# Query rows turned by crossbar DMA, raw correlation, loops written out, and an earlier symmetric addition

## The diff under test

- Query rows: the normalised rows are split into two f16 halves by ScalarE and GpSimd, and both halves are turned by DMA; four f32 transposes on TensorE and VectorE's remainder out of PSUM go.
- Raw correlation: the correlation is summed over queries that are not centred, straight from the projection's banks (a high half by ScalarE, a low half by VectorE). Row and column means are taken out of the 128 by 128 result once, in the second key batch.
- The query's norm and variance go by the key stage's forms: square on ScalarE, one sum on VectorE, variance terms on GpSimd.
- All loops of tiles and batches are written out.
- In the key stage the symmetric addition stands ahead of the moments and the low halves in VectorE's step, no longer between its two halves of statistics.

```diff
                 def query_proj(i, k, half):
-                    pe.wait_ge(q_lo, i + 1)
...
+                    pe.wait_ge(q_th[k], query_turned(i))
+                    wait(pe, q_qcl, 2 * i + half - 3)
...
                 def query_step(i, k):
...
-                    if has(i + 1):
-                        query_turn(i + 1, 1 - k)
                     query_proj(i, k, 0)
...
                 # VectorE
                 def query_step(i, k):
-                    either(query_moments, key_moments, i + 2, k)
+                    if has(i - 1):
+                        query_sum_squares(i - 1, 1 - k)
+                    either(query_affine, key_affine, i + 2, k)
+                    if has(i - 1):
+                        query_invert_norm(i - 1, 1 - k)
+                    either(query_moments, key_moments, i + 3, 1 - k)
                     if has(i - 1):
                         query_hats(i - 1, 1 - k)
-                    either(query_affine, key_affine, i + 2, k)
-                    if has(i - 1):
-                        query_centre(i - 1, 1 - k)
-                    if has(i + 1):
-                        query_rest(i + 1, 1 - k)
+                        query_q_low(i - 1, 1 - k)
+                        query_invert(i - 1, 1 - k)
                     query_stats(i, k, 0)
-                    if has(i - 1):
-                        query_invert(i - 1, 1 - k)
                     query_stats(i, k, 1)
...
+                def query_q_low(i, k):
+                    for half in range(2):
+                        at = slice(half * HW, half * HW + HW)
+                        nc.vector.tensor_tensor(qcl[:, k, at], Q_PR[(2 * k + half) % 4][:, :], qch[:, k, at], ALU.subtract).then_inc(q_qcl, 1)
...
+                def query_turn(i, k):
+                    wait(sp, q_proj, 2 * i - 2)
+                    sp.wait_ge(q_hi, i + 1)
+                    sp.dma_start_transpose(out=xTh[:, k, :, :], in_=xhh[:, k, :]).then_inc(q_th[k], 16)
+                    sp.wait_ge(q_lo, i + 1)
+                    sp.dma_start_transpose(out=xTl[:, k, :, :], in_=xhl[:, k, :]).then_inc(q_th[k], 16)
...
                 # VectorE, key stage
                 def batch(b):
...
+                        if b == 1 and t < 2:
+                            less_columns(t)
...
                             key_invert_root(b, t - 1)
...
+                        if t in (3, 4) and there(b, t - KT):
+                            key_symmetric(b - 1, t - 3)
                         if there(b, t + 3):
                             key_moments(b, t + 3)
                         if there(b, t - 1):
...
                         key_stats(b, t, 0)
-                        if t in (3, 4) and there(b, t - KT):
-                            key_symmetric(b - 1, t - 3)
...
                         key_stats(b, t, 1)
```

More of the change, by code:

```diff
@@ L142, in wait @@
         def wait(eng, s, v):
-            if isinstance(v, int) and v <= 0:
+            if v <= 0:
                 return
@@ L220, in head_stats, with sum_terms, variance_terms @@
             return last
[L222 to L234, removed]
-            link(nc.gpsimd.tensor_tensor(dm, dm, dm, ALU.mult))
[L236 to L244, removed]
+        def sum_terms(par, n):
+            return hb[0:n, par, :, :].rearrange("p h (e k) -> p h e k", e=2)[:, :, :, 0:3:2]
+        def variance_terms(link, par, n, c_den, half_unit):
+            dm, m2, num, den = rsm[0:n, par, :], rsm[0:n, 2 + par, :], rsm[0:n, 4 + par, :], rsm[0:n, 6 + par, :]
+            nc.gpsimd.tensor_tensor(m2, hb[0:n, par, :, 2], hb[0:n, par, :, 5], ALU.add)
+            link(nc.gpsimd.tensor_tensor(dm, hb[0:n, par, :, 1], hb[0:n, par, :, 4], ALU.subtract))
+            link(nc.gpsimd.tensor_tensor(dm, dm, dm, ALU.mult))
+            link(nc.gpsimd.tensor_scalar(dm, dm, float(D // 4), None, ALU.mult))
+            link(nc.gpsimd.tensor_tensor(m2, m2, dm, ALU.add))
+            nc.gpsimd.tensor_scalar(num, m2, col(C_NUM, n), 1.0, ALU.mult, ALU.min)
+            return nc.gpsimd.tensor_scalar(den, m2, col(c_den, n), half_unit, ALU.mult, ALU.add)
         def spread(v, n, heads):
@@ L253, in rows, with over_tiles, query_turned @@
         def rows(i):
-            return slice(i * P, i * P + P) if isinstance(i, int) else bass.ds(i * P, P)
-        def over_tiles(eng, first, last, head, tail, step):
-            for i in range(first, first + head):
+            return slice(i * P, i * P + P)
+        def over_tiles(first, last, step):
+            for i in range(first, last + 1):
                 step(i, i % 2)
[L260 to L265, removed]
+        def query_turned(i):
+            return 32 * (i // 2 + 1)
         def has(i):
-            return not isinstance(i, int) or 0 <= i < QT
+            return 0 <= i < QT
         def either(query, key, i, k):
@@ L301, in build @@
         assert cv.at == at_free
-        q_qcq, q_turned = sem("q_qcq"), sem("q_turned")
-        q_cent1 = sem("q_cent1")
         q_ld = [sem("q_ld0"), sem("q_ld1")]
[L305 to L308, removed]
+        q_th = [sem("q_th0"), sem("q_th1")]
+        (q_bn, q_mv, q_std, q_rinv, q_aff, q_xhat, q_acc, q_hi, q_lo, q_proj, q_stats, q_sq, q_ss, q_nrm, q_rc, q_hat,
+         q_qch, q_qcl, q_qcq, q_tr, q_trc, q_fc, q_part, q_parts, q_rden, q_r) = (sem("q_" + n) for n in (
+             "bn mv std rinv aff xhat acc hi lo proj stats sq ss nrm rc hat "
+             "qch qcl qcq tr trc fc part parts rden r").split())
+        corr_dve, corr_pe, corr_pool = sem("corr_dve"), sem("corr_pe"), sem("corr_pool")
+        COPIED, ADDED, LESS_COLUMNS, ROW_SUMS, ROW_MEANS, CORR_NORM = (1, 2), (3, 4), (5, 8), (6, 9), (7, 10), 11
+        TURNED, COLUMN_SUMS = (1, 2), (3, 4)
+        CENTRED, NO_DIAGONAL, SQUARED = (1, 4), (2, 5), (3, 6)
         XT, Q_PR, TR, FC = banks[0], banks[1:5], banks[5], banks[6:8]
@@ L346, in at_seam, with over_batches @@
         def at_seam(T):
-            return isinstance(T, int) and T < 2
+            return T < 2
         LASTQ = (QT - 1) % 2
-        def over_batches(eng, batch):
-            batch(0)
-            with eng.Fori(1, NB - 1) as b:
+        def over_batches(batch):
+            for b in range(NB):
                 batch(b)
-            batch(NB - 1)
         def there(b, t):
-            return not isinstance(b, int) or 0 <= b * KT + t < NKT
+            return 0 <= b * KT + t < NKT
         def one(b):
-            return slice(b, b + 1) if isinstance(b, int) else bass.ds(b, 1)
+            return slice(b, b + 1)
         cv.at = after_msb
@@ L474, in _ @@
                 sp.dma_start(f_last3[0:P - 1, :], f_last_row.partition_broadcast(P - 1)).then_inc(ld_f, 16)
-                def query_step(i, k):
[L478 to L482, removed]
+                def query_turn(i, k):
[4 more added lines that the diff above has]
+                    sp.dma_start_transpose(out=xTl[:, k, :, :], in_=xhl[:, k, :]).then_inc(q_th[k], 16)
+                def query_step(i, k):
+                    if i >= 2:
+                        sp.wait_ge(q_xhat, i - 1)
+                        sp.dma_start(xin[:, k, :], xf[rows(i), :]).then_inc(q_ld[k], 16)
+                        query_turn(i - 2, k)
+                over_tiles(0, QT - 1, query_step)
                 def key_turn(b, t):
@@ L509, in key_batch @@
                             key_turn(b, t - 2)
-                for b in range(NB):
-                    key_batch(b)
+                over_batches(key_batch)
                 key_turn(NB - 1, KT - 2)
                 key_turn(NB - 1, KT - 1)
-                sp.wait_ge(q_fev, 6)
                 for t in (KT - 2, KT - 1):
@@ L531, in query_sum_rows, with query_low @@
                     nc.gpsimd.tensor_tensor(acc_q[:, :], acc_q[:, :], xh[:, k, :], ALU.add).then_inc(q_acc, 1)
+                def query_low(i, k):
+                    pool.wait_ge(q_hi, i + 1)
+                    wait(pool, q_th[k], query_turned(i - 2))
+                    nc.gpsimd.tensor_tensor(xhl[:, k, :], xh[:, k, :], xhh[:, k, :], ALU.subtract).then_inc(q_lo, 1)
                 def query_parts(i, k):
-                    pool.wait_ge(q_ss, i + 1)
+                    pool.wait_ge(q_stats, i + 1)
                     wait(pool, q_r, i - 1)
-                    ratio_parts(chain(pool, q_part, i * 2), k, P).then_inc(q_parts, 1)
+                    variance_terms(chain(pool, q_part, i * 4), k, P, C_DENQ, 0.5 / QR_SCALE).then_inc(q_parts, 1)
                 def query_ratio(i, k):
                     pool.wait_ge(q_rden, i + 1)
-                    dst = qr[:, i, :] if isinstance(i, int) else qr[:, bass.ds(i, 1), :].rearrange("p a h -> p (a h)")
+                    dst = qr[:, i, :]
                     nc.gpsimd.tensor_tensor(dst, rsm[:, 4 + k, :], rsm[:, 6 + k, :], ALU.mult).then_inc(q_r, 1)
[L543 to L546, removed]
                 def key_low(b, t):
@@ L644, in _ @@
                 pool.partition_all_reduce(col(WMAX), col(WMAXP), P, RMAX).then_inc(w_all, 1)
```

(131 more changed lines are left out.)

215 lines of the change are left out of this document (87 added, 128 removed).

## What the kernel has to compute

```python
f_q, f_k, f_v = (proj(q), proj(k), proj(v))          # layer norm, then @ w_in.T, 8 heads of 128
cosine_sim = dots / (qn[..., :, None] * kn[..., None, :])
q_centered = f_q - f_q.mean(-1, keepdims=True)
q_ratio = 2.0 * jnp.minimum(q_var, 1.0) / (q_var + 1.0)     # q_var over the 128 of a head, ddof=1
feat_corr = jnp.einsum('hnd,hne->hde', q_flat, q_flat) / q_flat.shape[1]   # q_flat: q_centered by head
feat_corr = feat_corr * (1.0 - jnp.eye(D))
decorr_scale = jnp.exp(-5.0 * norm(feat_corr) / (D * D))
mixed = cw * cosine_sim + vw * cosine_sim * decorr_scale + ww * var_component
out = jnp.einsum('hqnm,hqmd->hqnd', mixed, f_v)              # k and v are the same context
```

## The kernel as it stood

| what | value |
|---|---|
| profiled execution | 1835.74 us, span 1834.0 us |
| busy over the span: TensorE, VectorE, ScalarE, GpSimd | 95%, 80%, 63%, 71% |
| 46 us of the query stage (138 to 184): TensorE, VectorE, ScalarE, GpSimd | 42.85, 42.48, 30.70, 23.79 us |
| 400 us of the key stage (600 to 1000): the same | 390.26, 334.43, 273.45, 341.56 us |
| TensorE clock granted | 0.85 and 0.89 in the first two slices of 46 us, 1.00 in most after that |

### Profiler output for the unedited kernel

The page is one execution under the profiler, slowest core; times in us unless marked ns, Lnnn a source line. Parts: engine busy times, 40 slices in busy tenths (PEclk is TensorE's granted clock), DMA queues, the critical chain, the costliest instruction groups (busy, mean ns, idle before and its releaser), DMA issues.

```text
span 1834.0 us, 41730 instructions
## 1 busy us (share of the span) xinstructions
PE 1736.3 (95%) x11076; PEld 975.6 (53%) x11076; DVE 1475.7 (80%) x5753; ACT 1146.7 (63%) x3399; POOL 1293.0 (71%) x3208
## 2 busy tenths in 40 slices
PE   4789999999999999999999999999999999999998
PEld 2445554555555555555555555555555555544444
DVE  6799998888888888888888888888888888666664
ACT  5576776666666677666766767666667666433332
POOL 4365458888888888888888888888888888412210
PEclk8899999999999999999999999999999999999999
DMA  4110114333333333332333333333333333111111
GB/s 164 29 29 29 37 33 79 75 76 74 73 77 71 73 72 78 72 74 71 76 72 73 74 75 77 71 73 74 77 71 72 77 74 58 26 54 61 58 57 41
DMA packets 240370, 122.70 MB, mean 67 GB/s; under 512 B 204754, under 2 KB 204909, under 8 KB 240300
## 3 DMA queue, kind: packets, MB, share of 16 engines
q1 hardware_dynamic: 236552, 115.16, 26.1%
q10 hardware_dynamic: 3748, 6.82, 1.0%
HBM read 67.12 MB, written 6.55 MB: 40 GB/s over the span
## 4 chain that ended last, share of the span: by engine, by line
DVE 38%; PE 37%; ACT 11%; issue 9%; DMA 2%; DVEq 1%; POOL 0%; ACTq 0%; SPq 0%; POOLq 0%
DVE hb L219 13%; DVE scratch L1417 12%; PE bank L207 10%; PE bank L205 10%; PE bank L206 10%; ACT scratch L1103 6%; PE bank L823 3%; DVE scratch L1444 2%; PE bank L796 2%; PE bank L798 2%; ACT hb L1081 2%; ACT rw L1092 1%; ACT nrm L1089 1%; DVE rc L1409 1%; DVE ss L1404 1%
## 5 line engine op out<-in xcount | busy, mean ns | idle before, releaser
L205 PE MATMUL bank<-wh,scratch 128*128 128x512 f16 (+1 forms) x1936 | 737.0, 381 | 3.7 <-DVE scratch L1417 2.9
L206 PE MATMUL bank<-wl,scratch 128*128 128x512 f16 (+1 forms) x1936 | 736.9, 381 | 0.0
L207 PE MATMUL bank<-wh,scratch 128*128 128x512 f16 (+1 forms) x1936 | 736.6, 380 | 0.0
L1417 DVE SCALAR_TENSOR_TENSOR scratch<-bank,rc,scratch 128x128 f16<-128x128 f32 (+1 forms) x1536 | 414.4, 342 | 66.0 <-ACT scratch L1103 65.9
L1103 ACT ACTIVATE scratch<-bank,rc 128x128 f16<-128x128 f32 (+1 forms) x1536 | 417.1, 381 | 51.8 <-DVE rc L1409 51.8
L590 POOL TENSOR_TENSOR scratch<-scratch,cf 128x512 f16<-128x512 f16 (+1 forms) x384 | 394.9, 1045 | 52.8 <-ACT scratch L1103 52.8
L219 DVE BATCH_NORM_STATS2 hb<-bank 128x6 f32<-128x128 f32 (+1 forms) x1736 | 368.4, 277 | 14.2 <-PE bank L207 9.5
L207 PEld LDWEIGHTS bank<-wh,scratch 128*128 128x128 f16 (+1 forms) x1936 | 195.2, 101 | 225.3 <-issue 3.3
L205 PEld LDWEIGHTS bank<-wh,scratch 128*128 128x128 f16 (+1 forms) x1936 | 195.9, 101 | 185.5 <-issue 4.1
L206 PEld LDWEIGHTS bank<-wl,scratch 128*128 128x128 f16 (+1 forms) x1936 | 195.3, 101 | 178.4 <-issue 3.3
L553 POOL TENSOR_TENSOR scratch<-xh,scratch 128x512 f16<-128x512 f32 x192 | 221.9, 1156 | 0.0
(11 more groups left out here) (256 smaller groups left out, 2446.0 us busy)
## 6 DMA issues: line engine op xcount, KB each, us to landing
scratch<-in_ctx_dram SPq DMA_DIRECT2D x160, 256.0 KB, 2.8
scratch<-in_x_dram SPq DMA_DIRECT2D x50, 256.0 KB, 2.6
out_dram<-scratch ACTq DMA_DIRECT2D x25, 256.0 KB, 2.1
scratch<-scratch SPq DMA_TRANSPOSE x384, 2.4
scratch<-in_ctx_dram SPq DMA_DIRECT2D x32, 164.0 KB
qu<-in_L_xattn_w_in_dram SPq DMA_DIRECT2D x4, 512.0 KB, 7.9
qu<-in_L_xattn_w_out_dram SPq DMA_DIRECT2D x1, 2048.0 KB, 11.5
qu<-in_L_ffn_W_dram SPq DMA_DIRECT2D x1, 768.0 KB
```

Of the source, the lines that this page charges most:

```text
L205: nc.tensor.matmul(bank[0:n, :], hi, w_hi, start=start, stop=False, skip_group_check=True)
L206: nc.tensor.matmul(bank[0:n, :], hi, w_lo, start=False, stop=False, skip_group_check=True)
L207: return nc.tensor.matmul(bank[0:n, :], lo, w_hi, start=False, stop=stop, skip_group_check=True)
L1417: last = nc.vector.scalar_tensor_tensor(out=kl[0:n, k, h, :], in0=bank[0:n, n_h * D:n_h * D + D], scalar=rc[0:n, k, h:h + 1], in1=kh[0:n, ...
```

## On the chip

New time over old: 0.9674, so faster.

The changed kernel takes 1775.68 us (median of four runs, 1775.46 to 1778.13) against 1836.23 us before on the same chip: 0.9674 of it, 95% interval 0.9658 to 0.9689, 60.6 us less. Its profiled execution took 1775.47 us, span 1773.8 us (1834.0 before).

What follows compares the result with a forecast made beforehand. The prediction took TensorE to bound the kernel in both the key and query stages. Its terms summed as 1836 - 26 - 17 + 3 = 1796 us; it predicted 1797 us, between 1780 and 1818 us.

Steps and rivals of the forecast that it cites:

- the 26 us counted for the addition's earlier place: Key stage: placing the symmetric addition earlier removes nearly all of TensorE's 33.9 us of waits; 26 us gained after a new wait.
- expected new wait: Key stage: part of the gain returns, as VectorE's round nearly matches TensorE's tile and the addition may delay the low halves.
- Means of the correlations, 3 us of crowding: Second key batch: taking the means out of the correlations there costs some 3 us of crowding.
- Query stage, 17 us: Query stage: a gain of 0.7 us a tile for 24 tiles, 17 us.
- The wait for the unit queries: Query stage: TensorE's 19.9 us wait stays in part; moments still precede unit queries on VectorE, ScalarE's high half the norm.
- VectorE's work: Query stage: VectorE loses at least 2.4 us a tile and gets two subtractions of about 0.69 us.
- VectorE stops being a second limit: Query stage: VectorE, at 42.48 of 46 us beside TensorE's 42.85, loses enough work to stop limiting.
- Row turns: Query stage: TensorE loses four turns of rows per tile, 1.1 us by the records, of which half is counted.
- Loops, nothing: All tile and batch loops: writing them out gains nothing, as no recorded TensorE wait belongs to a loop's turn.
- The way to the other side: Whole kernel: fetching written-out programs stalls engines 0.3 us on 217 tiles; with late unit queries, near 1850 us; slower 0.04.

## Afterwards

### Why the prediction was right in direction and too small

The forecast was 1797 us (its own sum gave 1796), 39 us less than before, with a range that ended at 1780 us; the kernel took 1775.7 us, 60.6 us less. Of the 60.2 us between the profiled executions, 41.0 lie in the key stage, for which 26 - 3 = 23 were forecast, and 19.3 ahead of it, for which 17 were.

**Main cause.** The symmetric addition, by which VectorE completes a batch's sum for TensorE, stands earlier in VectorE's step; most of the gain came from that. Moved by itself in the old kernel it took 44.3 us off (1835.2 to 1790.9 us); put back in the new kernel it cost 40.4 us (1775.7 to 1816.1 us). That the addition would be ready before TensorE asks was right (3.4 us before, in a steady batch), and so was that its wait lay on the path.

**The step that failed: the 26 us counted for the addition's earlier place.** Moved by itself it was worth 44.3 us. The forecast took the recorded waits for the addition, 33.9 us, as the most there was, and gave 8 us of them back to an expected new wait. Both were wrong.
- A wait cost TensorE more than its record. In one batch the group of twelve matmuls ahead of the second turn took 3.56 us where it takes 2.59, for a recorded wait of 0.81 us. Ahead of the application it took 2.91 us, for a recorded 0.16. The four turns and the application behind a wait took 0.06 and 0.10 us longer themselves. Together 0.97 + 0.06 + 0.32 + 0.10 = 1.45 us a batch, by which a steady batch also became shorter when the addition alone was moved (40.64 to 39.19 us); the key stage of that run was 44.7 us shorter.
- No new wait came. The addition went to where VectorE has to wait for ScalarE's high half anyway, and in the batch looked at VectorE's round with the first addition became 0.50 us shorter (6.82 to 6.32 us). The forecast had feared that it would delay the low halves.

**Means of the correlations, 3 us of crowding: right.** The forecast set 3 us against the gain for taking row and column means out of the correlations in the second key batch. The whole change's key stage is 3.7 us longer than that of the move alone (1221.9 against 1218.2 us). The excess lies where the means are taken out: the first batch from turn to turn took 43.1 us for 39.2 in a steady one, and 39.2 with the move alone. TensorE waits there for GpSimd, which takes part of the means and the diagonal out: of 3.2 us on five outer products, 2.9 us are on four for tiles of the second batch.

**Query stage, 17 us: near in its sum by luck, not in its parts.** The time to the first turn of a sum fell by 19.3 us. The 24 tiles from the first turn of unit queries to the last gained 25.4 us, 1.06 a tile where 0.7 was forecast, and a cost at the start that nobody forecast took 6.6 us back.
- The wait for the unit queries was said to stay in part. In the steady tiles it went altogether: a tile takes 7.12 us for 8.43, and TensorE is busy for all of 46 us. Of the 13.9 us still recorded, 6.5 are one wait near the start.
- VectorE's work was priced by means that held blocked time. The second instruction of the squares took 1.08 us beside GpSimd's subtraction (1.03 in the mean) and 0.18 us without it. With the new form of the squares alone the old kernel took 1827.7 us, 9.7 less (interval about 4.8 to 10.8); with the old form put back the new kernel took 1776.9 us, the same as without within the spread of its runs. That VectorE stops being a second limit was right: it is busy for 36.70 of 46 us, TensorE for all of them.
- Row turns, counted as half of 1.1 us a tile, were a fair price: four of them hold TensorE for 0.43 us in the steady tiles before.
- A cost at the start was not foreseen. The first unit queries are turned at 60.0 us, not 53.4. Rows can now be turned only after GpSimd has formed the low half, and GpSimd comes to that at 38.6 us, behind a reduction over partitions. TensorE then waits 11.6 us for the DMA. This is read from the trace; no run took it away.

**Loops, nothing: wrong by some 7 us.** The forecast put the written-out loops at nothing. Written out alone, in the old kernel, they gave 7.1 us (interval about 4.6 to 10.8). Its reason was that no wait of TensorE belonged to a loop's turn, but the turn cost VectorE time, and VectorE had hardly any slack (42.48 of 46 us busy). Steady query tiles went from 8.17 and 8.67 us by turns to 8.08 each, and 4.4 us of the 4.5 by which the profiled execution was shorter lie ahead of the first turn of a sum. A steady batch of the key stage became 0.15 us shorter (40.64 to 40.49 us), which a few long batches took back in that execution; where the rest of the 7.1 us lies is not shown. With the addition moved a steady batch takes 39.19 us in either form.

**The way to the other side**, written-out programs fetched too slowly at 0.3 us a tile, did not occur: TensorE is busy for 400 of 400 us in the written-out key stage. Its price did not add up either: 0.3 us on 217 tiles are 65 us, which on the forecast's own sum makes 1861 us and not 1850.

What stays open: how the rest of the query stage's gain divides among centring, row turns and the low halves. The three single changes (44.3, 7.1 and 9.7 us alone) come near the whole 60.6 us, but they are no account of it: the loop's turn and the blocked squares lay in the same VectorE round, and the whole also holds the gain of the work that went and the costs of the start and of the means.

### What to carry to other kernels

Price a wait of TensorE by the starts of the matmuls around it, not by the recorded idle time; with many short waits the difference was 45 us against 34. An instruction that another engine is waiting for should stand where its own engine would be idle, such as behind a request to a third engine; in the round measured here that cost 0.09 us (6.32 against the 6.23 of the round ahead, which has no addition) instead of 0.59 (6.82). Before a mean duration from the profile is taken as work, look whether it is the same when its neighbour on another engine does not run.

### What the hardware showed that was not expected

- The same VectorE instruction on 128 by 16 elements took 1081 ns in the median beside a GpSimd subtraction, and ended 0.03 to 0.04 us behind it in 18 tiles of 19; in the tile without one beside it, it took 181 ns.
- A stream of 512-column matmuls started one every 0.216 us while each was recorded as 0.38 us long, so that the record of a wait behind them was 0.16 us short (0.81 us recorded, 0.97 lost).
- A turn of the loop in VectorE's program left it idle for about 0.39 us in the query stage, with no releaser in the trace; tiles took 8.17 and 8.67 us by turns, and 8.08 us each with the loop written out.
